# First layer's start: separate load counts, a separate fill of the chunk buffer, a new order of turns

### What is the reference?

```python
def _L0_attn_ref(x, Wq, Wk, Wv, Wf1, Wf2, Wg1, Wg2, Wo, norm_w):
    q = silu(x @ Wq); k = silu(x @ Wk); v = x @ Wv
    log_f = log_sigmoid(x @ Wf1 @ Wf2)
    s = 1.0 - exp(log_f)
    out = _gsa(q, k, v, s, log_f)          # two scans over the tokens
    out = out * sigmoid(x @ Wg1 @ Wg2)
    out = rms_normalised(out) * norm_w
    return out @ Wo
...
# x1 = x + attn * silu(experts): the first layer's output, which the second layer reads
```

### What does the change do?

The identity matrix, the first 128 columns of the tables, gets a load and a count of its own (`ident_load`), and the sync queue issues it first, waiting for nothing. The four projection weights join `w_fg` on a count `first_loads`; these loads wait only for the fill of `w_fg` (`fg_clear`), the first of GpSimd's fills. The rest stays on `loads`. TensorE waits for each count where it first reads such data. The fill of `kv_chunks` becomes GpSimd's first turn (c), with a count that the sync queue waits for before it writes that buffer. VectorE no longer waits for loads ahead of its normalisation; its scaling of `w_out` becomes a turn of the read-out stream. The strings of all five engines for the first layer are new; GpSimd has one turn more, the c, and VectorE one more r.

```diff
@@ -285,18 +285,17 @@
         y, silu_y = sb("y", P, 2, NT, D), sb("silu_y", P, NT, D)
         part = sb("part", P, 2, NT, D)
 
-        loads, expert_loads, wide_loads = sem("loads"), sem("expert_loads"), sem("wide_loads")
+        loads, expert_loads, first_loads, ident_load = sem("loads"), sem("expert_loads"), sem("first_loads"), sem("ident_load")
         x_loads = [sem(f"x_loads{p}") for p in range(NP)]
-        init, scaled = sem("l0_init"), sem("out_scaled")
-        pairs = [(tables[:], const[0]),
-                 (w_q[:], w["Wq"]), (w_k[:], w["Wk"]), (w_kv[:, 0:D], w["Wk"]), (w_kv[:, D:2 * D], w["Wv"]),
-                 (w_f2[0:GDK], w["Wf2"]), (w_f2[64:64 + GDK], w["Wf2"]), (w_f2[32:32 + GDK, 0:D], w["Wg2"]),
+        fg_clear, init, chunks_clear, scaled = sem("fg_clear"), sem("l0_init"), sem("chunks_clear"), sem("out_scaled")
+        first_pairs = [(w_q[:], w["Wq"]), (w_k[:], w["Wk"]), (w_kv[:, 0:D], w["Wk"]), (w_kv[:, D:2 * D], w["Wv"])]
+        pairs = [(tables[:, P:], const[0][:, P:]), (w_f2[0:GDK], w["Wf2"]), (w_f2[64:64 + GDK], w["Wf2"]), (w_f2[32:32 + GDK, 0:D], w["Wg2"]),
                  (w_out[:], w["Wo"]), (norm_w[:], w["norm_w"].rearrange("(p a) -> p a", a=1)),
                  (gate_t[:], w["gate_w"]), (route_bias[:], w["expert_bias"].partition_broadcast(P))]
         fg_pairs = [(w_fg[:, 0:GDK], w["Wf1"]), (w_fg[:, 32:32 + GDK], w["Wg1"])]
         expert_pairs = [(dst[:, e:min(e + 4, E + 1)], src[:, e:min(e + 4, E + 1)]) for e in range(0, E + 1, 4)
                         for dst, src in ((w_in_t, w["w_in"]), (w_down_t, w["w_down"]))]
-        N_LOADS, N_FG, N_EXPERTS = 16 * len(pairs), 16 * len(fg_pairs), 16 * len(expert_pairs)
+        N_LOADS, N_FIRST, N_EXPERTS = 16 * len(pairs), 16 * len(fg_pairs + first_pairs), 16 * len(expert_pairs)
 
         g_jobs = (["x_t", "fg1", "qk", "kv", "f0", "f1", "gate", "mid0", "mid1", "decay", "near0", "near1"]
                   + [f"spread{i}{a}" for i in range(2) for a in range(2)]
@@ -320,15 +319,17 @@
         with nc.Block() as block:
             @block.sync
             def _(sync):
-                sync.wait_ge(init, 1)
-                for dst, src in fg_pairs:
-                    sync.dma_start(dst, src).then_inc(wide_loads, 16)
+                sync.dma_start(ident, const[0][:, 0:P]).then_inc(ident_load, 16)
+                sync.wait_ge(fg_clear, 1)
+                for dst, src in fg_pairs + first_pairs:
+                    sync.dma_start(dst, src).then_inc(first_loads, 16)
                 for dst, src in pairs:
                     sync.dma_start(dst, src).then_inc(loads, 16)
                 for dst, src in expert_pairs:
                     sync.dma_start(dst, src).then_inc(expert_loads, 16)
 
                 def slot_attention():
+                    sync.wait_ge(chunks_clear, 1)
                     for b in range(B):
                         G.wait_emptied(sync, (b, "kv"))
                         if b:
@@ -364,8 +365,7 @@
             @block.tensor
             def _(pe):
                 def slot_attention():
-                    pe.wait_ge(loads, N_LOADS)
-                    pe.wait_ge(wide_loads, N_FG)
+                    pe.wait_ge(ident_load, 16)
                     for b in range(B):
                         h = xn_t[:, b % 2]
                         job = (b, "x_t")
@@ -376,6 +376,8 @@
                         G.is_filled(last, job)
                         yield
                         G.wait_emptied(pe, job)
+                        if b == 0:
+                            pe.wait_ge(first_loads, N_FIRST)
                         job = (b, "fg1")
                         G.wait_free(pe, job)
                         pe.matmul(G.tile(job)[0:64, 0:T], w_fg[:], h, start=True, stop=True)
@@ -392,6 +394,8 @@
                             last = pe.matmul(G.tile(job)[:, t * 2 * D:(t + 1) * 2 * D], h[:, t * P:(t + 1) * P], w_kv[:], start=True, stop=True)
                         G.is_filled(last, job)
                         yield
+                        if b == 0:
+                            pe.wait_ge(loads, N_LOADS)
                         G.wait_emptied(pe, (b, "fg1"))
                         for t in range(NT):
                             G.wait_free(pe, (b, f"f{t}"))
@@ -755,6 +759,7 @@
             @block.gpsimd
             def _(pool):
                 pool.memset(w_fg[:], 0.0)
+                pool.drain().then_inc(fg_clear, 1)
                 pool.memset(half_pow[:], -0.5)
                 pool.memset(floor[:], -FLOOR)
                 pool.memset(half_floor[:], 0.5 * FLOOR)
@@ -763,9 +768,13 @@
                 pool.memset(v_state[:, :, 0:1], 0.0)
                 pool.memset(chunk_decay[:, :, :, NCH - 1:NCH], 0.0)
                 pool.memset(no_bias[:], 0.0)
-                pool.memset(kv_chunks[:], 0.0)
                 pool.drain().then_inc(init, 1)
                 pool.wait_ge(init, 1)
+
+                def clear():
+                    pool.memset(kv_chunks[:], 0.0)
+                    pool.drain().then_inc(chunks_clear, 1)
+                    yield
 
                 def norm():
                     for p in range(NP):
@@ -811,12 +820,10 @@
                             ins.then_inc(SM["y"], 1)
                             yield
 
-                turns(TURNS0["gpsimd"], n=norm(), g=slot_attention(), r=read_out(), m=moe())
+                turns(TURNS0["gpsimd"], c=clear(), n=norm(), g=slot_attention(), r=read_out(), m=moe())
 
             @block.vector
             def _(dve):
-                dve.wait_ge(loads, N_LOADS)
-                dve.tensor_scalar(w_out[:], w_out[:], norm_w[:], None, ALU.mult).then_inc(scaled, 1)
 
                 def norm():
                     step = Chain(dve, SN["step"])
@@ -841,6 +848,7 @@
 
                 def slot_attention():
                     step = Chain(dve, SG["step"])
+                    dve.wait_ge(loads, N_LOADS)
                     for b in range(B):
                         p = b % 2
                         job = (b, "qk")
@@ -922,6 +930,9 @@
 
                 def read_out():
                     step = Chain(dve, SR["step"])
+                    dve.wait_ge(loads, N_LOADS)
+                    dve.tensor_scalar(w_out[:], w_out[:], norm_w[:], None, ALU.mult).then_inc(scaled, 1)
+                    yield
                     for b in range(B):
                         p = b % 2
                         for i in range(2):
@@ TURNS0 @@
     "sync": (
-        "ggrgrggrgrrgrgrr"),
+        "ggrgrgrgrgrgrgrr"),
     "tensor": (
-        "ggggmmggmmmgggmmggmmgmmgmgmmgmgmmmmggmmggmmggggggggmmmmgggrgggmrggrmmmrgggmmggmgmmgmgmrgrgggggggggggggmmmmgggr"
...
-        "rgmmmmgmgggggggmmggmmmmgmmggmmgmgmgmmgmmmgmrmmmrgmgmmgrmmmgrmgmmmgmmgmgmggggmmmmggmmmmggmmggmgmmmgmmmmgrmmggmm"
-        "mmrgmmrmmmmrmmrrrr"),
+        "ggggmmggmmmgggmmgmgmmgmgmgmmgmgmmmmggmmmmggmmmggmggggggmmmmgggrgggrmmggrmmrmgggmrgmgrgggggggggmmggggggggmmmmgg"
...
+        "gmmggggmgmgmmggrgrggmmmmggmmmmgmmmgmmmgmmrmmmrgmmmggmmmgmgmmmmrmgmmgmgmrggggmmmmgmgmmmggggmmgmmmgmmmrggmmrgmmg"
+        "mmrmmmrmmmrmmmrmrr"),
...
     "gpsimd": (
-        "nnggmmmmmmmmmmmmgmgnmrmmmmmgmgmmrmmmmmmmmmmmmggnmmmmmmmmmmmmmmmrmmggmmmmmmmmmmmmmmmrmmggmmmmmmmmmmmmmmmrmmggmm"
...
+        "cnnggmmmmmmmmmmmmmmngmgrmmmmmggmmrmmmmmmmmmmmmggmnmmmrmmmmmmmmmmmmmggmmmmrmmmmmmmmmmmmmggmmmmrmmmmmmmmmmmmmggm"
...
     "vector": (
-        "nnnggmmmmmmgggmggmmggmggmmggmggmggmmgggggmmnrrggrrnrrrrrmgggmggmggrrggmggmggmggmmrmgggggmmrrggmrrrrrrmmrgggrgg"
...
+        "nnnrggmmmmmmmgggmggmggmggmmggmmggmmggmmgggggmmnrrnggrrmrrrrrrgggmggmggmrggmggrggmggmmgggggmmrrggrrrrrrrmmgggrg"
...
```

More of the change, by code:

```diff
@@ L1842 @@
     "sync": (
-        "ggrgrggrgrrgrgrr"),
+        "ggrgrgrgrgrgrgrr"),
     "tensor": (
-        "ggggmmggmmmgggmmggmmgmmgmgmmgmgmmmmggmmggmmggggggggmmmmgggrgggmrggrmmmrgggmmggmgmmgmgmrgrgggggggggggggmmmmgggr"
-        "gggmmggmmrmmrrgggmmgmgmgrmmgrgmmgmgmmgmgmmmmggmmggggmgmgggmmmmmggggggrggmmmrgggmmgmrgrmmmmgmmgmgmmmggmmmmggmmg"
-        "mgmmmggmmggmgmgggmmmrmmggggggrggmmmrmrgggmmgrgmmmmgmmmgmgmmrgmgmmmggmmgmgmmmggmmggmgmgggmmmrmmggggggrggrmmmrgg"
-        "gmmgmrgrmmmmgmmgmgmmmggmmmmggmmgmgmmmggmmggmgmgmgmgmmmrgggrgggrgmmgmmrmrgmgmmgmmmgmmmrgmmmmgmmgmmgmmmmgrgmmmmg"
@@ L1849 @@
-        "rgmmmmgmgggggggmmggmmmmgmmggmmgmgmgmmgmmmgmrmmmrgmgmmgrmmmgrmgmmmgmmgmgmggggmmmmggmmmmggmmggmgmmmgmmmmgrmmggmm"
-        "mmrgmmrmmmmrmmrrrr"),
-    "scalar": (
[L1852 to L1856, removed]
+        "ggggmmggmmmgggmmgmgmmgmgmgmmgmgmmmmggmmmmggmmmggmggggggmmmmgggrgggrmmggrmmrmgggmrgmgrgggggggggmmggggggggmmmmgg"
@@ new lines @@
+        "grgggrggmrmmmrgggmmgmgmgrmgmgmmmmgrgmmgmgmmgmgmmmmggggggggmmmmmggggggrggmmmmrrgggmmgmrgmmmgmmgmgmmgmgmmmmgrgmm"
+        "mgmgmmmmgggggmmgggmmmmrgmgggggrggmmmmrrgggmmgmrgmmmgmmgmgmmgmgmmmmgrgmmmgmgmmmmgggggmmgggmmmmrgmgggggrggmmmmrr"
+        "gggmmgmrgmmmgmmgmgmmgmgmmmmgrgmmmgmgmmmmgggggmmgggmmmmmgrgggggrggmmmmrrgggmmmmgmmgmmmmgmmmgmgmmmmgrgmmmmggmmgm"
```

(17 more changed lines are left out.)

### Where does the old version spend its time?

How to read it: one execution, slowest core, us unless ns; L and a number is a source line. 1 busy time by engine, 2 the same in 40 slices (tenths; PEclk the granted TensorE clock), 3 DMA queues, 4 the chain that set the end, 5 groups by cost and what they waited for, 6 DMA issues and landing times.

```text
span 1279.5 us, 26758 instructions
## 1 busy us (share of the span) xinstructions
PE 1108.2 (87%) x10208; PEld 821.9 (64%) x10224; DVE 975.5 (76%) x2240; ACT 651.2 (51%) x1244; POOL 508.0 (40%) x498
## 2 busy tenths in 40 slices
PE   3897999999999999567988998998999999988965
PEld 1676677777777777435656666576666675665653
DVE  2677687878788768577678877877778887979763
ACT  2562646565565564234554564565556545545422
POOL 3230323333233232274534644554355435445221
PEclk9998999999999999768998999999999999989998
DMA  5012000000000000140000000000000000000000
GB/s 164 7 32 81 10 2 22 1 23 5 12 18 6 5 11 1 36 171 9 12 3 11 13 10 12 11 12 11 1 13 11 1 11 11 12 17 20 9 22 16
DMA packets 25420, 27.32 MB, mean 21 GB/s; under 512 B 8480, under 2 KB 20144, under 8 KB 25296
## 3 DMA queue, kind: packets, MB, share of 16 engines
q1 hardware_dynamic: 24864, 24.84, 6.8%
q10 hardware_dynamic: 432, 0.79, 0.2%
HBM read 16.11 MB, written 2.10 MB: 14 GB/s over the span
## 4 chain that ended last, share of the span: by engine, by line
PE 29%; DVE 18%; ACT 4%; issue 3%; DMA 2%; POOL 1%; SPq 0%; POOLq 0%; DVEq 0%; ACTq 0%
PE bank L1293 4%; PE bank L1265 3%; PE bank L1257 2%; DMA l_s<-l_x 2%; PE bank L1411 2%; PE bank L1303 2%; DVE l_sq L1740 2%; PE bank L1419 2%; DVE sim_max L1766 1%; DVE sim L1772 1%; PE bank L1355 1%; DVE l_qk L1748 1%; DVE l_sq L1746 1%; DVE norm L1736 1%; PE bank L1342 1%
## 5 line engine op out<-in xcount | busy, mean ns | idle before, releaser
L810 POOL TENSOR_TENSOR y<-y,part 128x256 f32<-128x256 f32 x128 | 96.0, 750 | 246.3 <-ACT part L728 245.0
L1601 POOL TENSOR_TENSOR l_turned<-l_qk,l_rot 128x256 f32<-128x256 f32 x128 | 108.8, 880 | 99.5 <-ACT l_qk L1478 99.5
L728 ACT ACTIVATE part<-bank,mix 128x128 f32<-128x128 f32 x272 | 84.6, 367 | 92.5 <-PE bank L596 90.5
L1605 POOL TENSOR_TENSOR rnorm<-norm,half_pow 128x16 f32<-128x16 f32 x32 | 106.4, 3324 | 3.2 <-DVE norm L1737 2.2
L1584 POOL TENSOR_TENSOR e_rstd<-e_var,half_pow 128x4 f32<-128x4 f32 x32 | 36.2, 1131 | 165.4 <-DVE e_var L1127 165.3
L1293 PE MATMUL bank<-l_w,l_h 128*128 128x512 f32 x192 | 95.1, 620 | 5.7 <-ACT l_h L1472 5.2
L596 PE MATMUL bank<-w_down_t,hid 128*128 128x128 f32 x544 | 90.1, 291 | 8.0 <-DVE hid L989 7.3
L596 PEld LDWEIGHTS bank<-w_down_t,hid 128*128 128x128 f32 x544 | 76.7, 196 | 27.2 <-issue 17.3
L587 PE MATMUL bank<-xn_t,w_in_t 128*128 128x256 f32 x272 | 85.4, 396 | 0.8 <-issue 0.8
L719 ACT ACTIVATE tanh_g<-bank 128x256 f32<-128x256 f32 x136 | 52.7, 388 | 58.4 <-PE bank L588 49.7
L588 PE MATMUL bank<-xn_t,w_in_t 128*128 128x256 f32 x272 | 82.3, 385 | 0.0
(11 more groups left out here) (266 smaller groups left out, 2992.8 us busy)
## 6 DMA issues: line engine op xcount, KB each, us to landing
l_v<-l_v SPq DMA_DIRECT2D x32, 130.0 KB, 2.3
e_w<-L_attn_w SPq DMA_DIRECT2D x4, 768.0 KB, 6.8
w_in_t<-L_ffn_w_in SPq DMA_DIRECT2D x4, 512.0 KB, 5.5
kv_chunks<-kv SPq DMA_DIRECT2D x128, 16.0 KB
l_wm<-L_ffn_w SPq DMA_DIRECT2D x2, 789.0 KB, 7.4
l_w<-L_ffn_w SPq DMA_DIRECT2D x2, 768.0 KB, 9.2
w_down_t<-L_ffn_w_down SPq DMA_DIRECT2D x4, 256.0 KB, 5.6
e_row<-L_attn_row SPq DMA_DIRECT2D x2, 512.0 KB, 5.4
```

What stands on the lines that cost most here:

```text
L728: last = act.activation(part[:, n % 2, t, :], M.tile(job)[:, t * D:(t + 1) * D], ACT.Copy, scale=mix[:, p, t, e:e + 1])
L810: ins = pool.tensor_tensor(y[:, p], y[:, p], part[:, n % 2], ALU.add)
L1601: last = pool.tensor_tensor(turned[:, t, hs, to], qk[:, t, hs, src], by, ALU.mult)
L1605: pool.tensor_tensor(rnorm[:, t, :], norm2[:, t, :], half_pow[:], ALU.pow).then_inc(SL["rnorm"], 1)
```

### What were the times without the change?

| | us |
|---|---|
| median of 3 executions | 1285.56 (1282.47 to 1285.59) |
| the profiled execution, its own time | 1281.68 |
| its span in the profile | 1279.5 |
| busy TensorE matmul / VectorE / ScalarE / GpSimd | 1108.2 / 975.5 / 651.2 / 508.0 |
| TensorE busy in 0 to 32 us | 9.68 of 32 |
| TensorE busy in 192 to 256 us | 59.89 of 64 |
| TensorE busy in 512 to 576 us, where the first layer ends and the second starts | 35.36 of 64 |

### What did the forecast say?

The prediction took a chain of loads to bound the first layer's start and TensorE to be the limit afterwards. It summed 1285.6 - 6.3 (start) - 1.5 (layer's end), the remaining order at zero, to about 1278 us, range 1268 to 1288.

### What happened to the run time?

Faster: a run takes 0.78% less time than it did.

The changed kernel takes 1274.30 us (median of 6 runs, 1269.60 to 1275.68) against 1284.08 us of the kernel before (6 runs). The ratio is 0.9922, 95% interval 0.9901 to 0.9943: faster by 0.8%, some 10 us. The profiled execution took 1275.36 us, its span is 1273.0 us; that is 6.5 us less than the span of before, so the two profiles show a little less than the medians do.

A forecast was written before the change was run, and what follows sets the result against it.

The forecast's parts named there:

- The rest of the new order priced at zero, give or take 6 us: First layer: the remaining changes to the engines' strings of turns are a reshuffle worth zero, give or take 6 us.
- The start releases the first transpose about 9 us earlier: Start of first layer: normalisation begins near 5 us instead of 14.3, TensorE's first transpose at about 9 us, 9 us earlier.
- Not all of that counts, since TensorE waits for all the expert weights: Before the expert stream: TensorE arrives at about 15 us instead of 24.41, but waits for weight traffic ending near 18.
- The start's gain is then 6.3 us: Start of the expert stream: TensorE begins it at 18.1 us instead of 24.4, a gain of about 6.3 us.
- What the start gains is kept, since TensorE is the limit afterwards: After the start: TensorE, 59.89 of 64 us busy from 192 us, keeps the gain unless the new turns lose it.
- The new string saves 1.5 us at the end of the layer: Before the last og transpose, TensorE idled 5.71 us; about ten expert turns kept back instead of six save 1.5 us.
- The other side, a new order that fits the batches worse: Eight batches: 1.5 us lost in each, 12 us against 7.8 gained, about 1290 us; chance of slower 0.14.

### Why was the prediction right, and what was wrong inside it?

The time and the direction were right (1278 us forecast, 1268 to 1288; measured 1274.3, ratio 0.9922). The sum behind them was not: it gave 6.3 us to the start, 1.5 to the end of the layer and nothing to the rest of the new order. **The main cause of the gain, as far as the runs can rank it, is the new order of turns; the earlier start adds the rest.** With the new strings alone, on the old start, the kernel took 1276.76 us against 1282.85 (ratio 0.9958, 0.9940 to 0.9975: 3 to 8 us). With the new start alone, on the old strings, it took 1279.38 us against 1282.85 (0.9972, 0.9958 to 0.9986: 2 to 5 us). Both parts are clear of noise, and the product, 0.9930, is the change's 0.9922 within its interval. These intervals overlap; that the order is the larger part rests on the medians and on the traces, where it takes away 4.4 us of TensorE's idle time in the first layer and the start leaves 2.9 us of lead. That the forecast came so near is partly luck: the start was put 2.8 us too high and the order 4.6 us too low, by these medians.

Two marks in TensorE's stream are used below: from_mid, the first matmuls that read the softplus of the first batch, at 33.42 us before, and near_v, the first matmuls of a batch's read-out.

- *The rest of the new order priced at zero, give or take 6 us.* This term was mis-sized, though within its give or take; with the layer's end the order is worth about 6 us. From from_mid to the second layer TensorE idled 49.8 us with the old strings (before, counting 2.8 us of matmuls that its trace did not record) and 45.5 with the new strings alone, and 2.3 us of that gain lie ahead of the layer's end. There its waits for hid, a result of VectorE in the expert stream, went from 5.7 to 2.5 us, those of the transposes of VectorE's k_state from 3.3 to none, while its waits for far, a result of VectorE in the read-out, grew from 1.3 to 5.9. The forecast did not read this from the strings; the run of the order alone showed it.
- *The start releases the first transpose about 9 us earlier.* Right: 8.11 instead of 18.27 us, 10.16 earlier. VectorE began its normalisation at 4.16 us, as the tokens landed.
- *Not all of that counts, since TensorE waits for all the expert weights.* Right as a mechanism. The traffic ended in the slice from 18 us, as forecast, and TensorE idled 4.53 us in front of the routing matmuls, the first work of the experts; they started at 19.39 us, 5.24 us earlier than before, for a forecast of 6.3.
- *The start's gain is then 6.3 us.* Mis-sized: 3.5 us by the medians. The missing term is the clock. Behind that idle time the clock was at 1.2 GHz; a pair of passes that took 0.59 us took 1.06, and from routing to the first from_mid matmul it took 11.17 us instead of 8.79. When the same code was run with matmuls filling the wait (too many, so that the wait's length was not kept), the same stretch took 8.80 us at full clock; the difference of 2.4 us is the clock's price. So 2.86 us of lead were left at from_mid. The Trainium skill, "TensorE: Matmul & The Clock Gate", section "Part 1: The HAM clock gate", says that TensorE's clock drops to 1.2 GHz when the engine goes idle; the trace agrees, with the 4.53 us of idle time and the doubled durations behind it.
- *What the start gains is kept, since TensorE is the limit afterwards.* Right in the new order: when the expert weights were counted in five groups, so that TensorE met no such wait, the kernel took 1265.94 us against 1282.85, and the lead over the same strings with the old start was 8.72 us at from_mid and 11.0 us at the second layer. In the old order the lead partly melted: with the same groups it went from 9.5 us at from_mid to 5.4 at the second layer. TensorE idled no longer than before on that way; it was busy 4.2 us longer, with its clock at 0.57 of full speed from 136 to 152 us, where it was 0.89 before. That one wait for all the expert weights costs about 0.48% of the time in either order, 6 us (0.9922 to 0.9874, and 0.9972 to 0.9924).
- *The new string saves 1.5 us at the end of the layer.* Right, and rather more: from the last near_v matmuls to the second layer TensorE idled 15.75 us instead of 17.89, 2.1 us less. The stretch itself is 0.82 us longer, since 2.96 us of expert work were kept back for it. Of the one wait that the forecast named, before the last transpose of og, the read-out's gated result, only 0.6 us went (5.71 to 5.09); the rest was filled ahead of it.
- *The other side, a new order that fits the batches worse.* It did not come about; the order was the better one with either start.

Left open: what the separate counts are worth by themselves. With them undone, and the early issue of the loads kept, the kernel took 1277.70 us against 1282.85 (0.9950, 0.9929 to 0.9970), whose interval overlaps the change's. Open too is which engine's string carries the order's gain, since the strings were changed only together, and how far the strings and the start set how long TensorE's clock is down: over the same stretch of the first layer it was busy for 458.8 to 468.8 us in the single traces, and executions of one kernel, the new strings on the old start, took 1272.46 to 1281.77 us at granted clocks of 0.960 to 0.951. This bears on the ranking too: the mean granted clock of the executions was 0.9560 with the new strings alone and 0.9525 with the new start alone, against 0.9548 before, so the order has had the better clock of the two.

### What carries over to other kernels?

An early start is worth what the next wait leaves of it: follow the released engine to its next semaphore, and see whether that counts more than the work needs. Here one count over all the expert weights, of which the first turns read a quarter, took 6 us, more than the early start kept. When a diff also carries a new order of work, price that order by a run of its own; by the medians it was worth more here than the earlier start. And before the idle times of two traces are compared, compare their counts of instructions: 16 matmuls missing from the trace of before showed as 2.8 us of idle time.

### What did the hardware show that was not expected?

A shorter start brought a slower clock. In the kernel before, the projections led into the expert matmuls without idle time, and these ran at full pace from 24.63 us; in the changed kernel the same work came earlier, met 4.53 us of idle time and ran at half pace to about 28 us. The clock had just risen ahead of that: the four matmuls of the last projection took 1.37 us, and 1.91 us where the expert weights were counted in groups and the clock rose only behind them. With the separate counts undone that idle time was gone, and the clock fell instead behind two shorter ones, of 1.52 and 2.13 us.

The clock column of the windows reads 1.00 for the first 16 us of the changed kernel, yet its projection matmuls there (a pair of 128x256 at 12.64 us, 1.06 us) took as long as a pair of expert matmuls at 21.23 us, in a stretch where the column shows 0.60, and the same form took 0.59 us at full clock. The first stretch of a profile is to be read by durations. The Trainium skill, "TensorE: Matmul & The Clock Gate", section "Part 1: The HAM clock gate", gives 1.2 GHz as the clock of a cold start; these durations agree with it, the column does not.
